# Two TensorE signals per FFN block instead of four, in a routed FFN - attention - FFN kernel

### What does this kernel compute?

```python
def _L0_ffn_ref(x, gate_w, gate_b, w0, b0, w1, b1, w2, b2):
    logits = xt @ gate_w.T + gate_b
    top_v, top_i = jax.lax.top_k(logits, TOP_K)
    h0 = jnp.einsum('td,ehd->eth', xt, w0) + b0[:, None, :]
    h1 = jnp.einsum('td,ehd->eth', xt, w1) + b1[:, None, :]
    act = h0 * jax.nn.silu(h1)
    out_all = jnp.einsum('eth,edh->etd', act, w2) + b2[:, None, :]
    out_te = jnp.transpose(out_all, (1, 0, 2))
    sel = jnp.take_along_axis(out_te, top_i[:, :, None], axis=1)
    w = jax.nn.softmax(top_v, axis=-1)[:, :, None]
    out = (w * sel).sum(axis=1)

x = x + 0.5 * _L0_ffn_ref(_layernorm(x, axis=-1), ...)
x = x + _L0_attn_ref(_layernorm(x, axis=-1), ...)
x = x + 0.5 * _L0_ffn_ref(_layernorm(x, axis=-1), ...)
```

### What was edited?

The first layer gives one signal to ScalarE per block, after both halves, where it gave one after each half. The turned block q + 2 and the results of block q - 1 share one signal, given after the last of them in PE's program, where each had its own. `turned` and `given` work out the count of that common semaphore for a block; all who waited for the old ones wait for it. PE's work and its order stay as they are.

```diff
+    def turned(q):
+        return q + 1 + (AHEAD + Y_LAG) * (q >= ONE)
+
+    def given(q):
+        return turned(q) + AHEAD + Y_LAG
...
     def pe_x(pe, q):
...
-        mm.then_inc(xT_ready, 1)
+        return mm
...
     def pe_first(pe, q):
...
-            mm.then_inc(h_ready, 1)
+        mm.then_inc(h_ready, 1)
...
     def pe_second(pe, q):
...
-        mm.then_inc(y_ready, 1)
+        return mm
...
     def pe(pe, q, own):
...
-            pe_x(pe, q + AHEAD)
+            mm = pe_x(pe, q + AHEAD)
         if q - Y_LAG in own:
-            pe_second(pe, q - Y_LAG)
+            mm = pe_second(pe, q - Y_LAG)
+        if q + AHEAD in own or q - Y_LAG in own:
+            mm.then_inc(turned_given, 1)
...
     def act_silu(act, q):
...
-            act.wait_ge(h_ready, CH * q + k + 1)
+            if k == 0:
+                act.wait_ge(h_ready, q + 1)
...
     def act_xT(act, q):
-        act.wait_ge(xT_ready, q + 1)
-        wait(act, h_ready, CH * (q - 1))
+        act.wait_ge(turned_given, turned(q))
+        wait(act, h_ready, q - 1)
...
     def act_y(act, q):
-        act.wait_ge(y_ready, q + 1)
+        act.wait_ge(turned_given, given(q))
...
     def dve_act(dve, q):
-        wait(dve, y_ready, q - 1)
+        if q > 1:
+            dve.wait_ge(turned_given, given(q - 2))
...
     def sp_x(sp, q):
-        wait(sp, xT_ready, q - XR + 1)
+        if q >= XR:
+            sp.wait_ge(turned_given, turned(q - XR))
...
-        wait(sp, h_ready, CH * (q - WR + 1))
+        wait(sp, h_ready, q - WR + 1)
```

More of the change, by code:

```diff
@@ L666, in experts @@
     to_ready, to_step = sem("to_ready"), sem("to_step")
-    xT_ready, xT_done = sem("xT_ready"), sem("xT_done")
+    turned_given, xT_done = sem("turned_given"), sem("xT_done")
     h_ready, silu_done, act_done = sem("h_ready"), sem("silu_done"), sem("act_done")
-    y_ready, y_copied = sem("y_ready"), sem("y_copied")
+    y_copied = sem("y_copied")
     m, expert, start, owner = {}, {}, {}, {}
```

### What does the profiler show before the change?

One profiled execution on the slowest core, in us unless ns is written; L12 is line 12 of the kernel. 1 busy time (PEld: TensorE's weight loads), 2 busy tenths in 40 slices (PEclk: granted clock), 3 DMA queues, 4 the chain that ended last, 5 costly groups with the idle time before them and its releaser, 6 DMA issues.

```text
span 785.4 us, 14606 instructions
## 1 busy us (share of the span) xinstructions
PE 604.5 (77%) x4465; PEld 401.6 (51%) x4465; DVE 419.4 (53%) x1578; ACT 362.7 (46%) x867; POOL 372.2 (47%) x458
## 2 busy tenths in 40 slices
PE   4147887779999777987786978887996777999950
PEld 3136776669988233333333424332323666888740
DVE  6536342613333877777776767767413533443425
ACT  1113232225554157675756666656552434454530
POOL 3863522870140664466666564513222465555550
PEclk9998887889999569898989788978655798999985
DMA  8555324356552221122111211110030244455419
GB/s 285 178 161 164 123 86 143 124 150 217 175 167 88 71 63 53 47 60 61 51 56 57 58 55 45 57 44 23 15 96 8 94 149 154 160 162 166 135 62 321
DMA packets 66155, 86.02 MB, mean 110 GB/s; under 512 B 11424, under 2 KB 46976, under 8 KB 66080
## 3 DMA queue, kind: packets, MB, share of 16 engines
q1 hardware_dynamic: 53312, 63.29, 25.1%
q0 software_dynamic: 8640, 17.97, 7.6%
q10 hardware_dynamic: 4128, 3.83, 1.4%
HBM read 31.85 MB, written 30.56 MB: 79 GB/s over the span
## 4 chain that ended last, share of the span: by engine, by line
PE 53%; issue 14%; DVE 7%; another core or an unknown queue 7%; ACT 7%; SPq 5%; DMA 3%; POOL 3%; ACTq 0%; POOLq 0%; DVEq 0%
PE ps L722 18%; PE ps L736 9%; PE ps L1035 7%; PE ps L1066 6%; ACT attn_pt L1169 3%; PE ps L1106 2%; PE ps L711 2%; SPq L1450 2%; SPq L1454 1%; PE ps L1051 1%; PE ps L360 1%; PE ps L737 1%; DMA second_y<-y_tokens 1%; POOL y_tokens L829 1%
## 5 line engine op out<-in xcount | busy, mean ns | idle before, releaser
L1351 DVE TENSOR_REDUCE attn_nm<-ps 128x2 f32<-128x512 f32 x256 | 169.1, 685 | 60.5 <-PE ps L1051 50.2
L1169 ACT ACTIVATE attn_pt<-ps 128x512 f32<-128x512 f32 x256 | 147.0, 594 | 107.2 <-PE ps L1035 93.1
L793 DVE SCALAR_TENSOR_TENSOR experts_act<-ps,route_cols,experts_silu 128x256 f32<-128x256 f32 x170 | 79.6, 482 | 199.4 <-ACT experts_silu L757 144.8
L722 PE MATMUL ps<-experts_xT,experts_w 128*128 128x256 f32 x680 | 181.4, 414 | 0.4 <-ACT experts_xT L763 0.4
L468 POOL DMA_INDIRECT x_rows<-route_xn,route_rows x128 | 125.1, 977 | 111.0 <-DVE route_rows L452 75.5
L722 PEld LDWEIGHTS ps<-experts_xT,experts_w 128*128 128x128 f32 x680 | 133.7, 207 | 18.8 <-ACT experts_xT L763 0.8
L1035 PE MATMUL ps<-attn_qa,attn_ka 64*128 64x256 bf16 x512 | 107.8, 312 | 43.1 <-ACT attn_pt L1169 22.7
L736 PE MATMUL ps<-w_table,experts_act 128*128 x680 | 109.2, 300 | 41.2 <-ACT experts_y_tokens L769 22.1
L757 ACT ACTIVATE experts_silu<-ps,route_cols 128x256 f32<-128x256 f32 x170 | 78.1, 477 | 99.0 <-PE ps L722 70.1
L736 PEld LDWEIGHTS ps<-w_table,experts_act 128*128 128x128 f32 x680 | 96.9, 205 | 46.2 <-issue 44.5
L1051 PE MATMUL ps<-attn_ka,attn_qa 64*128 64x256 bf16 x512 | 106.2, 310 | 6.0 <-DMA attn_qa<-kq_pieces 3.1
(11 more groups left out here) (173 smaller groups left out, 709.3 us busy)
## 6 DMA issues: line engine op xcount, KB each, us to landing
experts_w<-w_table SPq DMA_DIRECT2D x85, 256.0 KB
experts_x<-x_rows SPq DMA_DIRECT2D x85, 132.0 KB
y_rows<-experts_y_tokens SPq DMA_DIRECT2D x46, 128.0 KB, 1.8
x_rows<-no_rows SPq DMA_DIRECT2D x24, 132.0 KB
kq_pieces<-attn_kqp SPq DMA_DIRECT2D x16, 192.0 KB
x_rows<-route_xn,route_rows POOLq DMA_INDIRECT x128
second_y<-y_tokens SPq DMA_DIRECT2D x8, 256.0 KB, 7.0
second_y<-y_tokens ACTq DMA_DIRECT2D x8, 256.0 KB, 7.7
```

What stands on the lines that cost most here:

```text
L722: mm = pe.matmul(ps[:, q % 2 * 2 + k, w * SLOTS:(w + 1) * SLOTS], m["w"][:, q % WR, at + k * P:at + (k + 1) * P], m["xT"][:, q % 2], start ...
L793: nc.vector.scalar_tensor_tensor(out=m["act"][:, q % 2, k], in0=ps[:, q % 2 * 2 + k, SLOTS:2 * SLOTS], scalar=route["col"](part, at, CH + ...
L1169: nc.scalar.activation(pt[:, g % 2, j, :], ps[:, SBK[h % 2], :], ACT.Exp, scale=SCALE).then_inc(exp_done, 1)
L1351: nc.vector.tensor_reduce(nm[:, qc, 2 * pair:2 * pair + 2], ps[:, SA[(UR * b + k) % len(SA)], :].rearrange("p (j t) -> p j t", t=S), AX.X, ...
```

### What were the times without the change?

| | before |
|---|---|
| time, median of 3 | 676.21 us (675.5 to 676.8) |
| span of the profiled execution | 785.4 us |
| mean granted TensorE clock there | 0.847 |
| PE / DVE / ACT / POOL busy | 77% / 53% / 46% / 47% |
| chain that ended last: PE, of it L722 / L736 | 53%, 18% / 9% |

### What happened to the run time?

Change in run time: +0.55%.

| | before | after |
|---|---|---|
| time, median of 20 runs each | 675.56 us (669.06 to 678.67) | 678.92 us (673.16 to 689.43) |
| ratio after to before | | 1.0055, 95% interval 1.0029 to 1.0081 |
| span of the profiled execution | 785.4 us | 682.9 us |
| mean granted TensorE clock there | 0.847 | 0.904 |

Each ratio, with its interval, leaves out the runs that are over 1.5% above the fastest of the same kernel, so it is not the quotient of the medians beside it (here 1.0050). By the ratio, the change made the kernel slower by 0.55%, 3.7 us (2.0 to 5.5).

The account below looks back on a forecast made before the run. TensorE sets the pace at 3.06 us a step, and a full pipeline hides the later signals. Exposed latency, partly covered, against a few waits saved on ScalarE sums to about +0.7 us: 676.9 us, range 674.0 to 680.2 (8 in 10).

Parts of the forecast that it names:

- within 0.2%: Outcome class for the whole kernel's time, given chance 0.43, against 0.22 for faster and 0.35 for slower.
- a rival that the prediction named: ScalarE's work bunches behind each signal, costing 0.05 us in each of 85 blocks: 680.5 us; chance of any slower end 0.35.
- a full pipeline hides the later signals: FFN steps: products about 0.47 us later, needed over 2 us later; copies about 1.1 us later, needed 3 us on.
- PE saves nothing: First layer: pieces cost alike per 128 columns, so the signal in its middle costs PE nothing that could be saved.
- the exposed latency: Filling and draining of each FFN and restarts after stalls: four to six places of about 0.5 us, less where waits cover.
- the long store waits: Five PE idle times ahead of L736, 18.1 us, ending with result copies that waited 15.8 us, read as for store slots.
- the fast case: Later copies reshuffle PE's stalls and one of five shrinks by 3 us: 673.2 us; chance of any faster end 0.22.

### Why was the prediction right on the full pipeline and too low in its size?

The prediction was 676.9 us, 0.7 above the 676.21 us then known for the kernel before, with 674.0 to 680.2 as its range and "within 0.2%" likeliest. Measured were 678.92 against 675.56 us, ratio 1.0055 (1.0029 to 1.0081): inside the range, but clearly slower, and about five times the forecast loss. That the range held it is owed to its width. The loss of 3.7 us is even near the 4.3 us of a rival that the prediction named, in which ScalarE's work bunches in every block, but that mechanism was not the one at work.

**The main cause.** With one signal at the end of the first layer, ScalarE can no longer do the first silu under the second half of PE's matmuls. What follows both silus comes later, and in a few of the 85 steps PE waits for it: in four steps of the first FFN, where VectorE's router work hangs behind a block's products, by 0.4 to 0.5 us each, and most of all at the start of each FFN, where a table load comes on top. With this half of the change alone the kernel took 684.24 us, ratio 1.0105 (1.0037 to 1.0172); with the other half alone, one signal for the turned block and the results, 677.27 us, ratio 0.9980 (0.9937 to 1.0022). With one signal in only 19 blocks, chosen around the steps that had grown, the trace lost 6.7 us over the two FFNs, where one signal in all 85 lost 7.1, and with two signals in those 19 and one in the other 66 the time was 1.0012 of before (0.9979 to 1.0044).

**Right: a full pipeline hides the later signals.** It said that the second layer and the copies have whole steps of slack. A full step takes 3.06 us before, after, and in each partial version. The rival that it named for a slower end, 0.05 us of bunching in each block, did not happen: with one signal in 66 blocks their full steps stayed at 3.06 us.

**Right: PE saves nothing.** From equal cost per column it said that a signal in the middle of the first layer is free. Steps of 3.06 us with two, three and four signals a block bear it out.

**Mis-sized: the exposed latency.** The term was four to six places of 0.5 us, then cut to 0.7 us because other waits might cover part; no row supported the cut. The unit was right. At blocks 7, 11, 15 and 20 of the first FFN the step grew by 0.46, 0.45, 0.46 and 0.40 us, one silu of 0.47. Filling exposed it, draining did not (the last step of each FFN is 2.84 us with and without the change). Most of the places lie in between. VectorE does router work behind a block's products. At blocks 7, 11 and 15 PE waits for that work before its next first layer: at block 7 it idled 1.16 us instead of 0.70, with the first layer's signals made one. At block 20 it waits for the product of block 18, which VectorE gives only after 4.8 us of router work. Such steps were in the trace of before, in the stretch where router lines stand between the blocks, and could have been counted there.

**Missed: a table load behind the signal.** At the start of each FFN ScalarE loads the silu's table. The load took 1.28 us, and it waits for the first layer's signal like the silu behind it. With two signals it ran under the second half of the block's first layer; with one it ran after it. The Trainium skill, page "ScalarE: Activation LUTs", section "What ACT_TABLE_LOAD costs", gives about 1283 ns for the instruction; the trace agrees with its 1.28 us. With one signal and the table loaded ahead, block 2 came 1.1 us and block 48 1.0 us sooner behind the block ahead than without, and the loss of the trace fell from 7.1 to 3.5 us, what the clock did at block 48 included. Its time was 677.94 us, ratio 1.0021 (0.9986 to 1.0056).

**Missed: what a longer wait does to the clock.** At the start of the second FFN, PE's wait for the router grew from 0.93 to 2.35 us in the kernel after. The granted clock was 1.00 from 534 to 538 us and 0.57 from 538 to 542, so mostly the lower of the two levels (1.2 GHz), and the first layer in it took 3.54 us instead of 1.97; the next block came 1.6 us late. In the runs where that wait was 2.27 us or more the slow layer was there; with the table loaded ahead the wait was 1.33 us, the clock stayed at 1.00 and the layer took 1.97. The Trainium skill, page "TensorE: Matmul & The Clock Gate", section "What's actually happening", says that the clock is set by how busy the engine has been; the trace agrees at this block, where the clock fell behind an idle time of 2.35 us.

**Misread: the long store waits.** The prediction built its fast case on five waits of PE for store slots, 18.1 us in all. They belonged to one unusual profiled execution of 785.4 us. In a profile of the same kernel with a span of 673.3 us PE waits once for a copy of results, for 0.7 us, so the fast case (673.2 us) had nothing to stand on. A span 109 us above the time was the warning.

**What stays open.** The profiled executions differ by more than the times: the one after loses 8.1 us in the FFNs against the 673.3 us one of before, the runs 3.7 us (2.0 to 5.5). That execution of the kernel after took 5.8 us more than the median of its runs. Of the 8.1 us about 0.8 at block 1 and part of what block 2 lost come from PE starting slowly for longer, which also showed in versions with two signals there, and 1.6 from the clock, which need not fall in every execution. How often either occurs in runs without a profile was not measured. The ratio of one signal alone (1.0105) lies above that of the whole change (1.0055), but the intervals overlap, so that the other half gives something back isn't shown. The steps of blocks 55 to 62 and 72, where PE waits for rows, are not explained. The step of block 59 grew by 0.7 us with two signals in the blocks just ahead of it, and not at all with one there, so the first layer's signals do not decide it. Block 72 does go with them: 0.35 to 0.55 us longer wherever the blocks ahead had one signal, 0.13 or less where they had two. Why was not tested.

### What carries over to other kernels?

A signal at the half of a producer's work costs the producer nothing here and lets the consumer start under the other half, so merging signals here saved only instructions that were off the path. Judge a later signal not by the full step but by the steps where something else hangs behind the consumer in its engine's order: list those steps in the trace, and charge each the consumer's extra piece of work. Look also for what else waits behind the same semaphore, such as a table load, and check that the span of the profile is near the time before its waits carry a sum.

### What did the runs show of the hardware?

A wait that grows can cost its own growth once more behind it. At block 48 the wait of PE for the router grew from 0.93 to 2.28 us with one signal for the first layer. The granted clock was 1.00 ahead of it and 0.81 and 0.77 on average in the two stretches of 4 us around and behind it, so at the lower of its two levels (1.2 GHz) for part of each, and the first layer there took 3.43 instead of 1.97 us: 1.35 us of waiting brought 1.46 us more.

A table load that ScalarE needs can hide under a matmul group or stand behind it, by where the signal lies: the same 1.28 us began 1.98 us into a first layer of 3.42 us with two signals, and at the end of the first layer with one.

At the very start of the first FFN, behind 5.6 us without matmuls, the first block's layer took 3.03 to 3.62 us, and in some versions the second one was slow too (2.33 to 2.52 instead of 1.89 us), with a granted clock of 1.00 in the rows of that stretch: there the shown clock does not account for PE's pace. The DMA engines were over 0.9 busy from 44 to 48 us, where this happens; whether that has a part in it was not tested.
